# Last cross attention: another order of the work on four engines, with the quantisation as one run

## The chip, the cores and the metric

The kernel runs on one core of a Trainium2 chip. The metric is the device time of one execution in microseconds; the median of three executions of the kernel before is 2060.47 us (2056.3 to 2063.51). One execution was profiled. In the text TensorE is PE (its weight loads PEld), VectorE DVE, ScalarE ACT, GpSimd POOL, and SyncE SP.

## The reference

The input is 32 batches of 112 rows by 256, with a context of 375 rows by 192 for each. Four sublayers follow one another, each added to the residual: a cross attention with 16 heads, a block of causal attention and eight experts (two for each row), a second cross attention with 8 heads of 64, and a linear layer whose input and weight are rounded to a small grid in blocks of 32. The stage of this change computes the last two, and for each batch:

```
n   = layernorm(x)                                  # 112 x 256
q   = n @ Wq          # 112 x 512
k   = ctx @ Wk ; v = ctx @ Wv                        # 375 x 512
p   = softmax(q_h k_h^T / 8)  for 8 heads
x   = x + concat_h(p_h v_h) @ Wo + bo
xq  = round_to_grid(layernorm(x) / s) * s            # s: per 32 columns, max|.| / 7.5
out = x + xq @ Wd^T + bias
```

## The kernel before

The stages are `cross_first`, `self_attention`, `experts` and `cross_last`, one after the other. The change is in `cross_last` alone, whose PE work begins at about 1396 us of the profiled execution and lasts to the end. Each engine has a function `step(b, par)` that lists, in an order written out by hand, what the engine does in the step of batch b; `over_batches` unrolls the first and the last steps and puts the steady ones in a loop of two batches. Engines run their own queue in order, and semaphores tie them together. Work of neighbouring batches is mixed: a PE step of the kernel before holds batches b to b-3.

The eight heads are four pairs ("units" 0 to 3). The work of one batch, with its line in the kernel before:

- PE: turning of the normalised rows xn (L1797), q (L1782), four tiles of k and three chunks of v (L179), scores of a unit (`pe_scores`, L99), turning of a unit's probabilities (`pe_turn`, L105), values of a unit (`pe_values`, L111), output product (L1802), turning of the quantised rows xd (L1797), last product (L1807).
- ACT: copies kT, qT, v, xT, oT, xdT out of PSUM, rounded copies kH and qH, the exponentials (`act_exp`, L131) and the copy of turned probabilities (`act_spread`, L127). There is one kT and one qT; kH, qH, kL and qL have two buffers.
- DVE: maximum of a unit's scores (`dve_max`, L116), `dve_normalise` of a unit (reciprocal L119 and two multiplications L123), `mix` (two L1687, which add the experts' rows), moments and application of two norms (L152, L166), the residual add x (L1725), the output add fo (L1733), and `quantise`, whose 13 instructions (L1180 to L1195, each waiting for the one ahead) were cut in three parts by CUT.
- POOL: differences kL (four tiles) and qL, `context_high` (a small add and two casts, L1491 and L1493) and `context_low` (L1499), the square roots of the norms (`pool_rstd`, L159 and L161), sums xb and xf, and `fetch` (two copies of indices L1476, a small add, two indirect DMAs L1482).

PSUM has eight banks: `quad` (four), `turned` (two), `out` and `proj`. In the kernel before, the output product and the last product both write `quad[3]`, the first in columns 0 to 255 and the second in 256 to 511, and `proj` takes k of tile 3 and v of chunk 2. Scores of units 0 and 2 take `quad[0:2]`, those of 1 and 3 `quad[2:4]`. A semaphore wait stands ahead of each reuse of a bank.

Of the kernel before, what the change touches and what calls it, by code (L numbers as in the profile page):

```python
# [21 lines left out]
T = 112  # L22
# [1362 lines left out]
def cross_last(nc, mem, ctx_t, w, residual, out):  # L1385
# [5 lines left out]
    with ExitStack() as ctx:  # L1391
# [62 lines left out]
        def emit(block):  # L1454
# [17 lines left out]
            def _(pool):  # L1472
# [50 lines left out]
                def step(b, par):  # L1523
                    if exists(b) and not (isinstance(b, int) and b == 0):
                        context_high(b, par)
                    if exists(b) and not (isinstance(b, int) and b == 0):
                        context_low(b, par)
                    if exists(b - 1):
                        pool.wait_ge(k_high, 4 * b - 1)
                        pool.tensor_tensor(kL[1 - par][:, 2, :], kT[:, 2, :], kH[1 - par][:, 2, :], ALU.subtract).then_inc(k_ready, 1)  # L1530
                    if exists(b - 1):
                        pool.wait_ge(k_high, 4 * b - 2)
                        pool.tensor_tensor(kL[1 - par][:, 1, :], kT[:, 1, :], kH[1 - par][:, 1, :], ALU.subtract).then_inc(k_ready, 1)
                    if exists(b - 3):
                        norm_f.pool_rstd(pool, b - 3)
                    if exists(b + 1):
                        norm.pool_rstd(pool, b + 1)
                    if exists(b - 3):
                        pool.wait_ge(x_ready, b - 2)
                        wait(pool, f_ready, b - 4)  # L1540
                        pool.tensor_tensor(xf[1 - par][:, :], row(residual, b - 3), bf[0:T, :], ALU.add).then_inc(xf_ready, 1)
                    if exists(b - 1):
                        pool.wait_ge(k_high, 4 * b)
                        pool.tensor_tensor(kL[1 - par][:, 3, :], kT[:, 3, :], kH[1 - par][:, 3, :], ALU.subtract).then_inc(k_ready, 1)
                    if exists(b - 1):
                        pool.wait_ge(mixed, 2 * b)
                        wait(pool, x_ready, b - 2)
                        pool.tensor_tensor(xb[1 - par][:, :], row(residual, b - 1), bo[0:T, :], ALU.add).then_inc(xb_ready, 1)
                    if exists(b + 4) and not (isinstance(b, int) and b + 4 == 0):
                        fetch(b + 4, par)  # L1550
                    if exists(b):
                        pool.wait_ge(k_high, 4 * b + 1)
                        pool.tensor_tensor(kL[par][:, 0, :], kT[:, 0, :], kH[par][:, 0, :], ALU.subtract).then_inc(k_ready, 1)
                    if exists(b):
                        pool.wait_ge(q_high, b + 1)
                        pool.tensor_tensor(qL[par][:, :, :], qT[:, :, :], qH[par][:, :, :], ALU.subtract).then_inc(q_ready, 1)  # L1556

                over_batches(pool, step, 4, 3, 6, 4)

            @block.scalar  # L1560
            def _(act):
# [7 lines left out]
                def step(b, par):  # L1569
                    if exists(b - 2):  # L1570
                        act.wait_ge(core.max_ready, 4 * b - 5)
                        wait(act, core.turned_ready, 4 * b - 10)
                        core.act_exp(act, 1)
                    if exists(b - 1):
                        act.wait_ge(k_mm, 4 * b - 2)
                        wait(act, k_ready, 4 * b - 7)
                        act.activation(kT[:, 0, :], psum["turned"][:, 0, :][:, 0:CTXE], ACT.Copy).then_inc(k_whole, 1)
                    if exists(b - 1):
                        act.wait_ge(k_mm, 4 * b - 3)
                        wait(act, k_ready, 4 * b - 6)  # L1580
                        act.activation(kT[:, 2, :], psum["turned"][:, 1, :][:, 0:CTXE], ACT.Copy).then_inc(k_whole, 1)
                    if exists(b - 1):
                        act.wait_ge(k_whole, 4 * b - 3)
                        wait(act, core.scores_ready, 4 * b - 11)
                        act.activation(kH[1 - par][:, 0, :], kT[:, 0, :], ACT.Copy).then_inc(k_high, 1)
                    if exists(b - 2):
                        act.wait_ge(core.turned_ready, 4 * b - 7)
                        wait(act, core.values_ready, 4 * b - 8)
                        core.act_spread(act, 0)
                    if exists(b - 2):  # L1590
                        act.wait_ge(core.max_ready, 4 * b - 4)
                        wait(act, core.turned_ready, 4 * b - 8)
                        core.act_exp(act, 3)
                    if exists(b - 2):
                        act.wait_ge(v_mm, 3 * b - 3)
                        wait(act, core.values_ready, 4 * b - 12)
                        act.activation(v[par][:, 0, :], psum["quad"][:, 0, :][0:KC, 0:INNER], ACT.Copy).then_inc(v_ready, 1)
# [535 lines left out]
```

## Time and profile before

| what | value |
|---|---|
| median of three executions | 2060.47 us |
| the profiled execution, its span | 2061.1 us, 2059.3 us |
| busy PE, PEld, DVE, ACT, POOL over the span | 94%, 81%, 66%, 53%, 46% |
| mean granted clock of TensorE | 0.967 of full speed |
| steady step of the last stage (1988.98 to 2008.90) | 19.92 us |
| last PE work, last DVE work | 2056.5 us, 2056.9 us |

The busy shares are means over four stages and say little about the last one. There one asks for a stretch in its middle, for the chain of waits of that stretch, and for the order in time of each engine. A row of the chain of waits gives start, length, and the engine with tile and line; a row of the order in time gives start, length, engine, line, operation, tiles and shape, with "xN" for N neighbours of one kind merged, whose length is from the first start to the last end.

### The profile page before, as it was taken

To read this page: it belongs to the slowest core of one execution; us is meant where nothing else is said; L and a number is where in the kernel's file an instruction comes from. 1 tells how busy PE (TensorE), PEld (TensorE's weight loads), DVE (VectorE), ACT (ScalarE), POOL (GpSimd) and SP (SyncE) were. 2 spreads that over 40 slices of the span, in tenths; PEclk is the share of its full clock that TensorE was granted. 3 is DMA by queue.
4 is the path that set the end of the run, shared out by engine and by line. 5 is a ranking of instruction groups with operands and counts; after the bars stand their busy time and mean duration, and the time that the engine had idled before them with its cause. 6 is when DMAs were issued, how large, how long until landed. Compare 5 with 4: busy or idle time off the path is not lost.

```text
span 2059.3 us, 59915 instructions
## 1 busy us (share of the span) xinstructions
PE 1942.2 (94%) x20383; PEld 1661.7 (81%) x20384; DVE 1359.1 (66%) x3326; ACT 1086.2 (53%) x2530; POOL 944.6 (46%) x1587
## 2 busy tenths in 40 slices
PE   7999999998899889869999999988999999999996
PEld 5888888887677677659999999977888888888885
DVE  6787888885475665654333333325888888888886
ACT  3555555554465665633222223326777777777773
POOL 4655656563254555540000000027776767667651
PEclk9999999999798998979999999999999999999998
DMA  8233232330350000021111111131111111111100
GB/s 225 86 97 98 83 111 83 101 97 2 140 186 18 22 18 22 18 84 31 36 36 38 36 36 38 36 99 42 42 33 39 38 33 41 30 42 38 28 15 10
DMA packets 98083, 118.87 MB, mean 58 GB/s; under 512 B 9442, under 2 KB 90466, under 8 KB 97890
## 3 DMA queue, kind: packets, MB, share of 16 engines
q1 hardware_dynamic: 91874, 103.32, 16.3%
q0 software_dynamic: 6144, 14.69, 2.4%
q8 instruction: 40, 0.66, 0.1%
q14 instruction: 25, 0.20, 0.0%
HBM read 67.26 MB, written 50.72 MB: 57 GB/s over the span
## 4 chain that ended last, share of the span: by engine, by line
PE 83%; DVE 6%; ACT 4%; another core or an unknown queue 2%; issue 2%; POOL 1%; DMA 1%; DVEq 0%; ACTq 0%; SPq 0%; POOLq 0%
PE ps_quad L1360 11%; PE ps_out L1375 10%; PE ps_proj L179 10%; PE ps_quad L530 5%; PE ps_quad L179 5%; PE ps_turned L105 4%; PE ps_quad L99 4%; PE ps_out L111 4%; PE ps_out L538 3%; PE ps_turned L179 3%; DVE w L988 3%; PE ps_quad L1782 3%; PE ps_quad L1802 3%; ACT w L811 2%; PE ps_turned L1079 2%
## 5 line engine op out<-in xcount | busy, mean ns | idle before, releaser
L1279 ACT ACTIVATE e_act_T<-ps_quad,fc_b 128x128 f32<-128x128 f32 x504 | 137.2, 384 | 313.3 <-PE ps_quad L1360 313.3
L1360 PEld LDWEIGHTS ps_quad<-e_xT,e_w_now 128*128 128x128 f32 x2016 | 234.6, 192 | 7.7 <-DVE e_xT L1319 3.9
L1360 PE MATMUL ps_quad<-e_xT,e_w_now 128*128 128x128 f32 x2016 | 235.7, 275 | 3.4 <-DVE e_xT L1319 3.4
L1375 PE MATMUL ps_out<-w,e_act_T 128*128 x1008 | 228.1, 379 | 0.8 <-DVE e_y L1327 0.8
L361 ACT ACTIVATE a_probsT<-ps_quad 125x1792 f32<-125x1792 f32 x96 | 160.0, 1666 | 100.6 <-PE ps_quad L530 100.6
L1504 POOL MEMSET c_cT<- 128x2 f32 x2 | 0.1, 102 | 460.6 <-DMA c_wk<-in_L_xattn_Wk 460.6
L1375 PEld LDWEIGHTS ps_out<-w,e_act_T 128*128 128x128 f32 x1008 | 186.6, 190 | 24.0 <-issue 1.2
L1316 DVE COPY e_w_now<-w 128x2048 f32 (+1 forms) x63 | 77.3, 1227 | 191.8 <-PE ps_quad L1360 188.5
L123 DVE TENSOR_SCALAR c_probs<-c_probs,c_recip 112x375 f32<-112x375 f32 x256 | 165.7, 688 | 4.6
L131 ACT ACTIVATE c_probs<-ps_quad,c_negmax 112x375 f32<-112x375 f32 x256 | 144.6, 572 | 26.3 <-DVE c_negmax L116 25.7
L116 DVE TENSOR_REDUCE c_negmax<-ps_quad 112x2 f32<-112x750 f32 x128 | 116.9, 934 | 51.3 <-PE ps_quad L99 48.2
L418 DVE TENSOR_REDUCE a_negmax<-ps_turned 112x2 f32<-112x750 f32 x128 | 120.2, 939 | 33.9 <-PE ps_turned L516 33.7
L127 ACT ACTIVATE c_probsT<-ps_turned 125x672 f32<-125x672 f32 x128 | 93.6, 732 | 83.8 <-PE ps_turned L105 83.8
L416 DVE TENSOR_REDUCE a_negmax<-ps_quad 112x4 f32<-112x1500 f32 x64 | 110.2, 1722 | 36.5 <-PE ps_quad L516 36.5
L988 DVE TENSOR_TENSOR w<-ps_quad,s_causal_t 112x1792 f32<-112x1792 f32 x32 | 64.8, 2025 | 81.7 <-remote 48.1
L105 PE MATMUL ps_turned<-ident,c_probs 112*125 112x112 f32 x768 | 107.1, 275 | 2.0 <-DVE c_probs L123 1.1
L105 PEld LDWEIGHTS ps_turned<-ident,c_probs 112*125 112x125 f32 x768 | 98.1, 188 | 13.1 <-issue 9.7
L1327 DVE TENSOR_TENSOR e_y<-ps_out,e_b 128x256 f32<-128x256 f32 x63 | 26.8, 425 | 118.9 <-PE ps_out L1375 118.9
L1556 POOL TENSOR_TENSOR c_qL<-c_qT,c_qH 128x448 fp32r<-128x448 f32 x32 | 36.9, 1152 | 117.6 <-ACT c_qH L1605 113.8
L356 ACT ACTIVATE a_kT<-ps_proj,a_bk 128x376 f32<-128x376 f32 x64 | 36.8, 575 | 100.8 <-PE ps_proj L179 100.8
L538 PE MATMUL ps_out<-a_probsT,a_v 125*32 125x112 f32 x3072 | 88.8, 265 | 0.0
L538 PEld LDWEIGHTS ps_out<-a_probsT,a_v 125*32 125x32 f32 x3072 | 73.5, 112 | 13.4 <-issue 13.4
(346 smaller groups left out, 5540.3 us busy)
## 6 DMA issues: line engine op xcount, KB each, us to landing
slots<-a_zeros SPq DMA_DIRECT2D x60, 512.0 KB, 5.0
a_cT<-in_ctx_t SPq DMA_DIRECT2D x32, 375.0 KB, 3.5
c_cT<-in_ctx_t SPq DMA_DIRECT2D x32, 375.0 KB, 3.2
w<-in_fc_t SPq DMA_DIRECT2D x2, 4096.0 KB, 19.0
w<-in_fc_t SPq DMA_DIRECT2D x8, 1024.0 KB
e_xg<-slots SPq DMA_DIRECT2D x63, 128.0 KB, 2.0
slots<-e_y SPq DMA_DIRECT2D x63, 128.0 KB, 1.7
out<-c_fo SPq DMA_DIRECT2D x32, 112.0 KB, 1.9
```

Of the source, the lines that this page charges most:

```text
L105: last = pe.transpose(self.turned[:, j, c * T:(c + 1) * T], self.probs[u][:, j, c * self.chunk:(c + 1) * self.chunk], ident[0:T, 0:T])
L116: dve.tensor_reduce(self.negmax[:, u, :], self.scores[u % 2], AX, ALU.max, negate=True).then_inc(self.max_ready, 1)
L123: last = dve.tensor_scalar(p, p, self.recip[:, u, j:j + 1], None, ALU.mult)
L131: last = act.activation(self.probs[u][:, j, :], self.scores[u % 2][:, j, :], ACT.Exp, bias=self.negmax[:, u, j:j + 1], accum_out=self.sums ...
L179: last = pe.matmul(dst, left, right, start=(i == 0), stop=(i == len(terms) - 1))
L361: act.activation(probsT[:, 2 * i:2 * i + 2, :, :].rearrange("p c r x -> p r c x"), quad[0:KC, :, 0:2 * HALF].rearrange("p r (c x) -> p r c ...
L418: dve.tensor_reduce(rows[:, 2 * half:2 * half + 2, 0], plain[0:T, :, 0:CTX], AX, ALU.max, negate=True)\
L538: last = pe.matmul(outs[32 * r:32 * r + 32, at:at + T], v[of][:, c, 8 * t + 2 * r + e, :], probsT[:, 3 * t + c, r, e * T:(e + 1) * T], sta ...
L988: dve.tensor_tensor(probsT.rearrange("p r (h t) -> p r h t", h=4), quad[0:T, :, 0:4 * T].rearrange("p r (h t) -> p r h t", h=4), causal_t[ ...
L1279: last = act.activation(act_T[par][:, c * TILE:(c + 1) * TILE], hidden[par][:, c // 4, (c % 4) * TILE:(c % 4 + 1) * TILE], ACT.Gelu, bias= ...
L1360: last = pe.matmul(hidden[par][:, c // 4, (c % 4) * TILE:(c % 4 + 1) * TILE], w1_now[:, k, c * 128:(c + 1) * 128], xT[par][:, k, :], start ...
L1375: last = pe.matmul(y_ps[:, 0:D], act_T[1 - par][:, c * TILE:(c + 1) * TILE], w2[:, bass.ds(e, 1), c, :].rearrange("p a d -> p (a d)"), sta ...
```

## The change

The list of each engine is rewritten; no instruction of the computation is added or dropped, and the amount of matrix work for a batch is the same. What differs in order:

| engine | order of one step after the change (batch in brackets) |
|---|---|
| PE | turn2(b-1), xn(b+1), last(b-3), scores0(b), scores1(b), out(b-2), turn3(b-1), q(b+1), scores2(b), scores3(b), values 3, 0, 1, 2 (b-1), v1(b), k0(b+1), k1(b+1), v2(b), turn0(b), k3(b+1), k2(b+1), turn1(b), xd(b-2), v0(b) |
| DVE | normalise1(b), apply_f(b-2), quantise(b-2) in one run, normalise2(b), apply(b+2), normalise3(b), mix(b+3), max0(b+1), max1(b+1), fo(b-2), x(b-1), moments(b+3), moments_f(b-1), normalise0(b+1), max3(b+1), max2(b+1) |
| POOL | rstd_f(b-2), xf(b-2), xb(b), qL(b+1), fetch(b+4), rstd(b+2), kL0(b+1), kL1(b+1), context_high(b+2), kL2(b+1), kL3(b+1), context_low(b+2) |
| PE before | xn(b), turn3(b-2), scores2, scores1 (b-1), values 2, 3, 1, 0 (b-2), k2, k0 (b), v0(b-1), scores3(b-1), turn0(b-1), q(b), k3, k1 (b), turn1(b-1), out(b-2), xd(b-3), scores0(b), last(b-3), turn2(b-1), v1, v2 (b) |

The banks change with it: the output product and the last product now write `proj`, and so do q and tile 0 of k. The DVE add fo now also waits for the output product, since both lie in one bank, and q waits for x and fo. On ACT the copy oT (after the values) stands ahead of qH. On POOL `fetch` stands behind qL. The core of the diff:

```diff
 # PE
+                    if exists(b - 3):
+                        pe.wait_ge(xdT_ready, b - 2)
...
+                        last_product(proj)
+                    if exists(b):
+                        pe.wait_ge(q_ready, b + 1)
+                        pe.wait_ge(k_ready, 4 * b + 1)
...
+                        scores(par, 0)
...
+                        scores(par, 1)
                     if exists(b - 2):
...
+                        pe.wait_ge(o_ready, b - 1)
...
+                        out_product(proj)
+                    if exists(b - 1):
+                        pe.wait_ge(core.probs_ready, 4 * b)
...
+                        core.pe_turn(pe, 3, ident)
+                    if exists(b + 1):
+                        pe.wait_ge(xT_ready, b + 2)
...
+                        if exists(b - 2) or exists(b - 3):
+                            if exists(b - 2):
+                                wait(pe, x_ready, b - 1)
+                            if exists(b - 3):
+                                wait(pe, f_ready, b - 2)
...
+                        q_product(proj)
 # DVE
-                    if exists(b - 4):
-                        quantise(b - 4, 2)
...
-                    if exists(b - 3):
-                        quantise(b - 3, 0)
...
-                    if exists(b - 3):
-                        quantise(b - 3, 1)
...
+                    if exists(b):
+                        dve.wait_ge(core.exp_ready, 4 * b + 2)
+                        core.dve_normalise(dve, 1, 4 * b + 2)
                     if exists(b - 2):
+                        norm_f.dve_apply(dve, b - 2, xq[:, :], row(residual, b - 2))
+                        dve.wait_ge(norm_f.rows_ready, b - 1)
                     if exists(b - 2):
+                        quantise(b - 2, 0)
+                    if exists(b - 2):
+                        quantise(b - 2, 1)
+                    if exists(b - 2):
+                        quantise(b - 2, 2)
+                    if exists(b):
+                        dve.wait_ge(core.exp_ready, 4 * b + 4)
+                        core.dve_normalise(dve, 2, 4 * b + 3)
...
+                    if exists(b - 2):
+                        dve.wait_ge(f_mm, b - 1)
+                        dve.wait_ge(xf_ready, b - 1)
+                        if exists(b - 1):
+                            dve.wait_ge(op_mm, b)
+                        wait(dve, f_out[par], 8 * (b - 2 - (par)))
+                        dve.tensor_tensor(fo[par][:, :], proj[0:T, D:2 * D], xf[par][:, :], ALU.add).then_inc(f_ready, 1)
+                    if exists(b - 1):
+                        dve.wait_ge(op_mm, b)
+                        wait(dve, f_mm, b - 1)
+                        dve.wait_ge(xb_ready, b)
+                        dve.tensor_tensor(row(residual, b - 1), proj[0:T, 0:D], xb[1 - par][:, :], ALU.add).then_inc(x_ready, 1)
 # POOL
+                    if exists(b + 1):
+                        pool.wait_ge(q_high, b + 2)
+                        pool.tensor_tensor(qL[1 - par][:, :, :], qT[:, :, :], qH[1 - par][:, :, :], ALU.subtract).then_inc(q_ready, 1)
                     if exists(b + 4) and not (isinstance(b, int) and b + 4 == 0):
                         fetch(b + 4, par)
...
+                    if exists(b + 2):
+                        norm.pool_rstd(pool, b + 2)
+                    if exists(b + 1):
+                        pool.wait_ge(k_high, 4 * b + 5)
+                        pool.tensor_tensor(kL[1 - par][:, 0, :], kT[:, 0, :], kH[1 - par][:, 0, :], ALU.subtract).then_inc(k_ready, 1)
...
+                    if exists(b + 2) and not (isinstance(b, int) and b + 2 == 0):
+                        context_high(b + 2, par)
```

## Rows read from the trace of the kernel before

**Rows 1.** Busy time by stretch: length, PE, PEld, DVE, ACT, POOL, clock, DMA, GB/s.
```profile
1700.00:1720.00 20.00, 20.00 (x164) 17.29 (x163) 17.73 (x44) 14.47 (x37) 14.02 (x22) 1.00 0.13 36
```

**Rows 2.** The chain of waits, steady stretch: start, length, engine, tile, line.
```profile
1988.98 0.71 PE ps_quad L99 x6
1989.68 0.84 PE ps_turned L105 x6
1990.52 1.79 PE ps_quad L1782 x16
...
1994.04 0.64 PE ps_turned L105 x6
...
1996.61 0.70 PE ps_quad L99 x6
1997.31 1.05 PE ps_quad L1807 x4
...
2002.17 1.21 PE ps_quad L99 x12
...
2008.90 0.71 PE ps_quad L99 x6
```

**Rows 3.** DVE in order of time, in one steady step.
```profile
1704.03 1.78 DVE L116 TENSOR_REDUCE c_negmax<-ps_quad 112x2 f32<-112x750 f32 x2
1705.73 0.15 DVE L119 RECIPROCAL c_recip<-c_sums 112x2 f32<-112x2 f32 x1
...
1711.29 0.15 DVE L119 RECIPROCAL c_recip<-c_sums 112x2 f32<-112x2 f32 x1
1711.48 0.74 DVE L123 TENSOR_SCALAR c_probs<-c_probs,c_recip 112x375 f32<-112x375 f32 x2
1712.14 0.42 DVE L1191 TENSOR_TENSOR c_mx_d<-c_mx_q,c_mx_t 112x256 f32<-112x256 f32 x1
...
1720.92 0.43 DVE L1733 TENSOR_TENSOR c_fo<-ps_quad,c_xf 112x256 f32<-112x256 f32 x1
1721.27 1.09 DVE L1687 SCALAR_TENSOR_TENSOR residual<-c_got,gate,residual 112x256 f32 x2
1722.28 0.41 DVE L166 TENSOR_SCALAR c_xq<-residual,c_norm_f_moments,c_norm_f_rstd 112x256 f32 x1
```

**Rows 4.** The chain of waits, last 30 us.
```profile
2031.19 1.95 PE ps_quad L1802 x8
...
2034.99 0.42 DVE residual L1725
...
2037.88 0.43 DVE c_mx_scale L1180
...
2043.13 0.42 PE ps_turned L1797 x2
...
2045.20 0.42 DVE residual L1725
```

**Rows 5.** DVE and POOL in order of time, where both read SBUF together.
```profile
1714.51 1.63 DVE L123 TENSOR_SCALAR c_probs<-c_probs,c_recip 112x375 f32<-112x375 f32 x2
1716.24 2.10 DVE L123 TENSOR_SCALAR c_probs<-c_probs,c_recip 112x375 f32<-112x375 f32 x2
...
1714.79 1.14 POOL L1556 TENSOR_TENSOR c_qL<-c_qT,c_qH 128x448 fp32r<-128x448 f32 x1 [3.83 <-ACT c_qH L1605]
1716.13 0.93 POOL L1493 CAST c_cH<-c_cT 128x376 fp32r<-128x376 f32 x2
1717.14 2.05 POOL L1499 TENSOR_TENSOR c_cL<-c_cT,c_cH 128x376 fp32r<-128x376 f32 x2
...
1406.51 2.15 DVE L1687 SCALAR_TENSOR_TENSOR residual<-c_got,gate,residual 112x256 f32<-112x256 f32 x2
```

**Rows 6.** The chain of waits, first 40 us of the stage.
```profile
1387.23 0.33 POOL c_index L1476 x2
...
1390.43 0.33 POOL c_index L1476 x2
```

More of the change, by code:

```diff
@@ L1523, in step @@
                 def step(b, par):
[L1524 to L1530, printed above, removed]
@@ L1542, in step @@
[L1542 to L1548, printed above, removed]
+                    if exists(b - 2):
+                        norm_f.pool_rstd(pool, b - 2)
@@ new lines, in step @@
+                    if exists(b - 2):
+                        pool.wait_ge(x_ready, b - 1)
+                        wait(pool, f_ready, b - 3)
+                        pool.tensor_tensor(xf[par][:, :], row(residual, b - 2), bf[0:T, :], ALU.add).then_inc(xf_ready, 1)
+                    if exists(b):
+                        pool.wait_ge(mixed, 2 * b + 2)
+                        wait(pool, x_ready, b - 1)
+                        pool.tensor_tensor(xb[par][:, :], row(residual, b), bo[0:T, :], ALU.add).then_inc(xb_ready, 1)
@@ L1560, in _ @@
+                    if exists(b + 1):
+                        pool.wait_ge(k_high, 4 * b + 8)
+                        pool.tensor_tensor(kL[1 - par][:, 3, :], kT[:, 3, :], kH[1 - par][:, 3, :], ALU.subtract).then_inc(k_ready, 1)
+                    if exists(b + 2) and not (isinstance(b, int) and b + 2 == 0):
+                        context_low(b + 2, par)
+                over_batches(pool, step, 4, 2, 4, 4)
             @block.scalar
@@ L1669, in _ @@
+                    if exists(b + 1):
+                        act.wait_ge(k_mm, 4 * b + 8)
+                        wait(act, k_ready, 4 * b + 3)
+                        act.activation(kT[:, 2, :], psum["quad"][:, 0, :][:, 0:CTXE], ACT.Copy).then_inc(k_whole, 1)
+                over_batches(act, step, 1, 3, 6, 2)
             @block.vector
@@ new lines, in step @@
+                    if exists(b + 2):
+                        wait(dve, xT_mm, b + 2)
+                        norm.dve_apply(dve, b + 2, xn[:, :], row(residual, b + 2))
+                    if exists(b):
+                        dve.wait_ge(core.exp_ready, 4 * b + 3)
+                        core.dve_normalise(dve, 3, 4 * b + 4)
+                    if exists(b + 3):
+                        mix(b + 3, 1 - par)
+                    if exists(b + 1):
+                        dve.wait_ge(core.scores_ready, 4 * b + 5)
@@ L2053, in cross_last @@
+                over_batches(pe, step, 1, 3, 6, 2)
     return emit
```

626 lines of the change are left out of this document (277 added, 349 removed).

## The prediction

> **What bounds the kernel now.** I read the busy time by stretch first. In the last stage PE is busy for the whole of a 20 us stretch at full granted clock, DVE for 17.7 us of it, ACT and POOL for 14 to 14.5 [rows 1]. So PE sets the pace, but DVE has little over 2 us to spare. The chain of waits confirms it: in the steady part it stays on PE from group to group, and the same group (lone scores of unit 3) comes again after 2008.90 - 1988.98 = 19.92 us [rows 2]. That is the step to be compared. Only in the last 30 us does the chain leave PE: two quantisations follow each other there, that of batch 30 and that of batch 31, each between a residual add and the next [rows 4]. Then I read DVE and POOL in order of time, because the order of DVE is what changes most, and because some DVE groups are far longer in one place than in another [rows 3, 5].
>
> **PE alone.** The matrix work is the same, so only what lies between groups can change. Scores of one unit alone cost 0.70 and 0.71 us, two units in a row 1.21 [rows 2]. Before, a step has one pair and two lone units; after, two pairs: 2 x 1.21 against 1.21 + 1.41, a gain of 0.20. A group after scores also pays: the turn behind lone scores takes 0.84, another turn 0.64 [rows 2], so 0.20. Before, that is paid by a turn and, by a share I can't separate, by the last product (1.05 with its wait for xdT); after, by the output product alone. That gains 0 to 0.25; I take 0.15. The floor of PE falls by 0.35 to 19.57.
>
> Against this stands one new wait. q now writes the bank out of which DVE reads fo and x, and between the output product and q there is only one turn, 0.64 [rows 2]. The output product's results are there 1.95 us after its start [rows 4], some 0.2 us after the next group could begin. Then fo, 0.35 to the next DVE instruction [rows 3], x 0.42 [rows 4], and two hand-overs of some 0.05. So x is done about 2.8 us after the start of the output product, where q could begin at 1.75 + 0.64 = 2.4. With the first weight load of q no longer hidden I take 0.45 (0.3 to 0.6). Behind q on PE stands everything else, so it is paid in full. If nothing else binds, a step takes 19.57 + 0.45 = 20.02: 0.10 more than before.
>
> **DVE as a ring.** The new wait ties DVE and PE into a ring, from one x to the next: x releases q, q and the second pair of scores release max3, and DVE then runs its list down to the next x. Its length, without any disturbance:
>
> - x to the end of scores 3: hand-over 0.1, q 1.79, a pair 1.21 [rows 2], results some 0.15 later: 3.25. Both moments and normalise0 (about 2 us) lie inside it.
> - max3 and max2: 1.70 for two (1705.73 - 1704.03) [rows 3]; max0 and max1 again 1.70.
> - three normalisations: 0.85 each (1712.14 - 1711.29) [rows 3]: 2.55.
> - the two norms' applications: 0.41 and a gap, 0.45 each [rows 3]: 0.90.
> - quantise in one run, from its first instruction to the turn of its result on PE: 2043.13 - 2037.88 = 5.25 [rows 4].
> - mix: 1.01 (1722.28 - 1721.27) [rows 3]; fo 0.35 and x 0.42: 1.78 together.
>
> The sum is 3.25 + 3.40 + 2.55 + 0.90 + 5.25 + 1.78 = 17.13. The ring fits under PE's 20.02 as long as disturbances take less than 2.9 us.
>
> **What disturbs DVE.** Two normalising multiplications take 0.74 where POOL does nothing [rows 3]. With qL of POOL running beside them they take 1.63, and with two casts and the first context difference 2.10 [rows 5]: losses of 0.89 and 1.36. The second multiplication starts when the POOL instruction ends; the two engines take turns. The two mixing instructions, which read two SBUF tiles, take 2.15 in the same company [rows 5] against 1.01: 1.14 lost. Maxima, moments and what reads PSUM are not stretched. So one DVE instruction that meets a long POOL instruction loses some 0.6 to 0.9 us.
>
> Now what lies beside what. The first instruction of quantise comes 3.15 + 1.70 + 0.85 + 0.45 = some 6.2 us after q begins. POOL's qL waits for qH, and qH now stands on ACT behind oT, which waits for the end of the values, 5.5 us after q's start; two copies of half a microsecond later qL starts, at 6.7, into the quantisation. Next on POOL is fetch, whose indirect DMAs leave DVE alone as far as the trace shows, some 3.2 us [rows 6]: the middle of quantise is covered. Then come the square root of a norm, kL0, kL1, the casts and kL2, from about 12 to 17 us after q. Quantise ends near 12.5, so DVE has normalise2, the application, normalise3 and mix in just this stretch, all of which can be stretched. In the kernel before, the three parts of quantise lie where POOL is waiting or issuing DMAs, and of the normalisations only two meet long POOL work.
>
> The count: qL against a multiplication of quantise 0.89; kL0, kL1 and the casts against normalise2, the application or normalise3, three times 1.36 / 2 = 0.68; mix once 0.57; the small POOL instructions (index copies, square roots) 0.4. Together 3.9. From below: if POOL's late instructions fall beside maxima and moments, only qL, one kL and small ones are left, 2 us. From above: every one of them takes its turn against DVE, kL2 against the second mix (0.57) and the application as well (0.68) and a square root (0.25): 5.4. I take 3.9, because each long POOL instruction in that stretch then costs DVE once, as it does in [rows 5]. The step: 17.13 + 3.9 = 21.03, 1.11 more than before. A late normalise2 also holds turn2, first on PE in the next step, but a PE that waits for DVE anyway pays that once.
>
> By the Trainium skill, page "SBUF — State Buffer", section "Who interferes with whom", a DVE instruction contends with POOL when it reads two SBUF inputs or runs in a two-port mode, and whoever starts first holds the shared pair for its whole length. No row here shows a tensor_tensor of quantise beside long POOL work. If these did not contend, the 0.89 and half of the 0.4 would go, and the step would be 19.9; the mix row speaks for the rule.
>
> **The ends.** At the start, POOL's fetch of batch 3 (3.2 us [rows 6]) and a square root stand ahead of the norm of batch 1 and behind qL(0); PE waits for it some 3 us, but then has less to wait for, as xn(0) is no longer behind two mixes. I take +1 (0 to 3). At the end, x(30) to x(31) takes 2045.20 - 2034.99 = 10.21 us [rows 4]; out(31) now stands behind last(30) on PE and fo(30) ahead of x(31) on DVE, which adds 1.95 [rows 4] and 0.35 [rows 3]. x(30) itself comes some 0.2 later, as quantise(29) is late in a step without q and k. Together +3.5.
>
> **The sum** against the profiled execution (2061.1, span 2059.3; 0.6 above the median): 28 full steps x 1.11 = 31.1, ends 3.5: 2061.1 + 34.6 = 2095.7, so 2096. Its own range, with losses of 3.2 to 4.7: 2076 to 2118.
>
> **Rivals.**
>
> - POOL and DVE miss each other (losses under 2.9). Then PE sets the step, 20.02: 28 x 0.10 + 3.5 = 6.3, 2067. For it: the quantisation's middle lies beside fetch, and PE is seamless before [rows 1]. Against: four POOL instructions of 1 us come just when normalise2 to mix do.
> - Faster: the full 0.45 is gained between PE's groups, q finds its bank free and DVE keeps up, so 19.47; the start costs 1, the end nothing: 2061.1 - 12.6 + 1 = 2049.5. It decides from the point at which x is done within 0.7 us of the output product's end. For it: DVE is free when that product ends. Against: both adds start only after it and their lengths are known.
> - Taking turns throughout, losses of 5.4: a step of 22.53, 28 x 2.61 + 3.5 = 76.6, 2138. This is also what the skill's page says where it has the loser blocked for the whole instruction. Against: in the rows the loser loses part of it, as it comes late.
>
> **How the numbers follow.** Chances: the forecast 0.42, the faster one 0.18, PE's pace 0.20, turns throughout 0.20. A measurement tells about 0.3% from no change, 2054.3 to 2066.7. Faster than that holds most of the faster case, 0.16; within it half of PE's pace and a rest, 0.13; slower 0.71. The range, 2050 to 2132, leaves out half of each outer case.
>
> **What would show it.** DVE busy or waiting for POOL for nearly the whole step, and PE with two waits a step: q for x (or fo), turn2 for a normalisation. A step over 20.5 us. Multiplications L123 with a mean over 0.7 us and a quantise instruction (L1181 or L1183) stretched by qL; mix stretched. Pairs of scores at 1.21. At the end, out(31) behind last(30). It would be wrong if PE stayed seamless, or if DVE still waited a microsecond for scores 0.

## The result, and the profile after

The changed kernel takes 2083.8 us (median of ten executions, 2077.71 to 2089.39) against 2060.07 us of the kernel before on the same chip: a ratio of 1.0118, with a 95% interval of 1.0098 to 1.0138. It is slower by 1.2%. The forecast was 2096 with a range of 2050 to 2132, and its own range for the likeliest case 2076 to 2118. The profiled execution has a span of 2082.0 us, 22.7 more than before.

To see where these went I cut the last stage at three points that all traces have: the first copy of indices on POOL (the stage's start), the add of x for batches 0 and 28, and the end. The starts of these rows, subtracted:

| | start to x(0) | x(0) to x(28) | a step | x(28) to the end | whole stage |
|---|---|---|---|---|---|
| before | 56.9 | 557.4 | 19.91 | 60.8 | 675.1 |
| after | 59.9 | 572.8 | 20.46 | 66.1 | 698.8 |
| difference | +3.0 | +15.4 | +0.55 | +5.3 | +23.7 |

So two thirds are in the steps, and over 8 us at the ends. The stages ahead, which are the same in both, end within a microsecond of each other in these two executions.

Busy time by stretch in the kernel after (columns as in [rows 1]), one stretch in the middle and the last two:

```profile
1700.00:1720.00 20.00, 19.31 (x163) 16.96 (x161) 17.80 (x43) 13.62 (x36) 13.61 (x22) 1.00 0.12 33
2040.00:2060.00 20.00, 13.67 (x101) 11.20 (x100) 13.10 (x40) 8.00 (x18) 1.43 (x3) 0.91 0.02 7
2060.00:2082.00 22.00, 8.54 (x20) 5.19 (x20) 8.35 (x24) 0.71 (x2) 1.43 (x3) 0.58 0.04 10
```

PE, busy for all of the same stretch before [rows 1], now stands for 0.7 us of it. At the end PE is busy for less than half of the time, and the granted clock is 0.58 of full speed.

The chain of waits over one step, where [rows 2] had PE from end to end:

```profile
1709.11 0.42 DVE residual L1747
...
1709.62 2.01 PE ps_proj L1784 x16
1711.63 1.24 PE ps_quad L99 x12
...
1716.78 1.09 DVE c_mx_t L1183
...
1725.11 1.22 DVE residual L1687
...
1727.54 1.27 DVE c_negmax L116 x2
...
1729.57 0.42 DVE residual L1747
...
1730.08 2.01 PE ps_proj L1784 x16
```

It goes from x to q, the two groups of scores, and then down DVE's list to the next x: 20.46 us from one to the other. That is the ring that the prediction described. What PE waits for in a step stands in the waits of the stretch 1500 to 1900 (engine and line, what it waited for, us in total, times, longest):

```profile
PE ps_proj L1784 <- DVE residual L1747: 13.8, 20, 0.8
```

q is the only group that PE waits for. From the start of turn3 to that of q it takes 1.50 us where 0.64 would do [rows 2], so PE loses 0.86 a step. Without that its groups take 20.47 - 0.86 = 19.61.

DVE and POOL in order of time in that step, to be held against [rows 3, 5]:

```profile
1712.89 1.78 DVE L116 TENSOR_REDUCE c_negmax<-ps_quad 112x2 f32<-112x750 f32 x2 [1.42 <-PE ps_quad L99]
...
1716.78 1.08 DVE L1183 TENSOR_TENSOR c_mx_t<-c_xq,c_mx_inv 112x256 f32<-112x256 f32 x1
...
1721.85 1.36 DVE L123 TENSOR_SCALAR c_probs<-c_probs,c_recip 112x375 f32<-112x375 f32 x2
...
1723.64 1.47 DVE L123 TENSOR_SCALAR c_probs<-c_probs,c_recip 112x375 f32<-112x375 f32 x2
1725.03 2.59 DVE L1687 SCALAR_TENSOR_TENSOR residual<-c_got,gate,residual 112x256 f32 x2
...
1716.42 1.16 POOL L1536 TENSOR_TENSOR c_qL<-c_qT,c_qH 128x448 fp32r<-128x448 f32 x1 [3.46 <-ACT c_qH L1629]
...
1721.69 0.97 POOL L1543 TENSOR_TENSOR c_kL<-c_kT,c_kH 128x376 fp32r<-128x376 f32 x1
1723.88 1.01 POOL L1546 TENSOR_TENSOR c_kL<-c_kT,c_kH 128x376 fp32r<-128x376 f32 x1 [1.21 <-ACT c_kH L1577]
...
1725.10 0.94 POOL L1493 CAST c_cH<-c_cT 128x376 fp32r<-128x376 f32 x2
```

Each long DVE instruction has its POOL instruction beside it: the quantisation's multiplication (0.43 in the last steps, where POOL is idle) has qL, normalise2 kL0, normalise3 kL1, mix the casts and kL2. The losses are 0.65, 0.62, 0.73 and 1.50 (against 0.74 for two multiplications and 1.09 for mix [rows 3]), 3.5 us together. On the page of the profile the multiplications L123 have a mean of 572 ns, where the prediction's sign was over 0.7 us and the kernel before had 688. In the stretch 1500 to 1900 one of them takes 0.40 undisturbed; their mean there was 706 ns before the change and is 575 after. With eight to a step, DVE lost some 2.4 us a step to POOL on them alone before the change, while PE stood for nothing [rows 1].

The end of the chain, to be held against [rows 4]:

```profile
2052.98 0.41 DVE residual L1747
...
2061.11 0.65 PE ps_quad L1799 x2
...
2062.20 2.05 PE ps_proj L1809 x4
2064.24 3.19 PE ps_proj L1804 x8
2067.96 0.41 DVE residual L1747
```

x(30) to x(31) takes 14.98 us instead of 10.21. out(31) stands behind last(30), as predicted, but both are also longer than the same groups were in full clock (1.12 and 1.95): PE had stood still for 4.7 us, and from 2061 to 2067.5 the granted clock was 0.54 of full speed.

The clock fell once more near the end, between x(29) and x(30). There the kernel after and the run with fillers on PE below have the same instructions and the same idle times of PE, none over 0.91 us. In the execution of the kernel after the granted clock was 0.52 from 2046.4 to 2049.9, and x(29) to x(30) took 17.05 us; in that of the other run it stayed at 1.00, and the same stretch took 15.45. One turn in each:

```profile
2048.16 1.44 PE L105 MATMUL ps_turned<-ident,c_probs 112*125 112x112 f32 x6
2044.81 0.81 PE L105 MATMUL ps_turned<-ident,c_probs 112*125 112x112 f32 x6
```

So 1.6 us of the column "x(28) to the end" can come and go without any edit; why the clock fell in one execution and not in the other is open.

### The profile page after: what moved, and what is told of

It reads as the page before. It is cut to its first block, busy times and chain, and to the rows that moved or that the text cites. A ratio compares the mean times of both kernels' runs of the same rounds, so it can differ in the third digit from the quotient of the medians.

```text
span 2082.0 us, 60086 instructions
## 1 busy us (share of the span) xinstructions
PE 1940.5 (93%) x20383; PEld 1670.9 (80%) x20384; DVE 1372.2 (66%) x3326; ACT 1073.8 (52%) x2530; POOL 939.7 (45%) x1587
## 4 chain that ended last, share of the span: by engine, by line
PE 61%; DVE 23%; issue 7%; ACT 4%; another core or an unknown queue 3%; DVEq 1%; POOL 1%; DMA 1%; ACTq 0%; SPq 0%; POOLq 0%
PE ps_quad L1360 10%; PE ps_out L1375 10%; PE ps_proj L179 7%; PE ps_quad L530 5%; PE ps_proj L1784 3%; DVE c_negmax L116 3%; PE ps_out L538 3%; DVE w L988 3%; DVE c_probs L123 3%; ACT w L811 2%; PE ps_quad L99 2%; PE ps_turned L1079 2%; PE ps_out L1070 2%; DVE residual L1687 2%
## 5 line engine op out<-in xcount | busy, mean ns | idle before, releaser
L123 DVE TENSOR_SCALAR c_probs<-c_probs,c_recip 112x375 f32<-112x375 f32 x256 | 135.8, 572 | 4.6
L105 PEld LDWEIGHTS ps_turned<-ident,c_probs 112*125 112x125 f32 x768 | 103.8, 189 | 9.6 <-issue 1.3
L1784 PE MATMUL ps_proj<-c_xT,c_wq 128*128 128x112 f32 x512 | 66.9, 286 | 19.3 <-DVE residual L1747 18.9
```

The source lines that it names most:

```text
L105: last = pe.transpose(self.turned[:, j, c * T:(c + 1) * T], self.probs[u][:, j, c * self.chunk:(c + 1) * self.chunk], ident[0:T, 0:T])
L123: last = dve.tensor_scalar(p, p, self.recip[:, u, j:j + 1], None, ALU.mult)
L1784: last = pe.matmul(to[:, t * T:(t + 1) * T], wq[:, k, t * 128:(t + 1) * 128], xT[:, k, :], start=(k == 0), stop=(k == 1))
```

## The experiments

The theory at the outset was the prediction's: a ring through x and q, lengthened because DVE and POOL take turns. The rival was the bare wait of q for the output product, fo and x, with DVE in time. Steps are means of q to q over 24 steady batches: 19.95 before, 20.47 after. The ratio is to runs of the kernel before beside it, whose median lay between 2054.8 and 2062.6; the two columns on the right are as above.

| run | time, us | ratio to before (95%) | step | start to x(0) | x(28) to the end |
|---|---|---|---|---|---|
| q behind the scores | 2074.68 | 1.0039 to 1.0076 | 19.96 | 65.1 | 65.8 |
| mix early | 2130.4 | 1.0311 to 1.0348 | 22.18 | 60.6 | 64.5 |
| fo early | 2103.61 | 1.0159 to 1.0216 | 21.11 | 60.2 | 65.1 |
| POOL cut short | 2077.74 | 1.0061 to 1.0099 | 20.27 | 60.0 | 64.6 |
| POOL short, late wait last | 2070.72 | 0.9975 to 1.014 | 20.13 | 60.0 | 64.5 |
| output product early | 2065.8 | 1.0001 to 1.0036 | 19.79 | 60.2 | 67.3 |
| the same, POOL short | 2058.71 | 1.0007 to 1.0041 | 19.79 | 58.4 | 66.8 |
| start: fetch last | 2086.55 | 1.0098 to 1.0139 | 20.47 | 60.3 | 66.2 |
| end: other order | 2081.11 | 1.0079 to 1.0113 | 20.47 | 60.6 | 59.1 |
| end: fillers on PE | 2082.96 | 1.0092 to 1.0137 | 20.47 | 61.9 | 65.2 |
| both ends | 2074.46 | 1.0044 to 1.0088 | 20.47 | 59.3 | 56.3 |
| both ends, output product early | 2056.47 | 0.9955 to 0.9993 | 19.79 | 59.4 | 59.9 |

### q behind the second pair of scores

```diff
-                        q_product(proj)
                         scores(par, 2)
...
                         scores(par, 3)
+                        q_product(proj)
```

> One part moved: the product q(b+1) goes from ahead of scores 2 and 3 to behind them, so that x no longer stands between the output product and the second pair of scores. Theory (DVE's list from one x to the next is a ring through q, stretched by POOL; DVE waits 1.4 us a step for scores 3 in it): the ring is cut, DVE's own work is about 19.05 us a step, PE's groups 19.6; a step of 19.6 to 19.8 us instead of 20.47, no wait of q, 28 x 0.75 = 21 us less: about 2063 us. Rival (DVE's total work with its losses is what bounds, wherever q stands): a step of about 20.4, time 2080 to 2084. Rival (PE's groups themselves became longer): the step stays and PE has no wait.

The ring is cut: PE waits for x no more, and the step falls by half a microsecond. It does not reach 19.6, and the start is 5 us longer. The chain of waits of this run shows the new term:

```profile
1706.86 1.21 PE ps_quad L99 x12
...
1710.63 1.40 PE ps_quad L99 x12
1712.02 1.97 PE ps_proj L1784 x16
```

Scores 2 and 3 write the banks of scores 0 and 1, so they wait for those exponentials. With q between them that wait was covered; now this pair takes 1.40 where the other takes 1.21, and twice in 20 steps a wait for them takes another 0.5 to 0.7 us. The mean step is 0.35 us over the expected floor; 0.2 of that lies in this pair and 0.13 in the turn ahead of it (0.77 to the start of the pair, where 0.64 was enough ahead of others). So the direction holds, and the expected size doesn't.

### mix ahead of apply_f

```diff
+                        mix(b + 3, 1 - par)
                         norm_f.dve_apply(dve, b - 2, xq[:, :], row(residual, b - 2))
...
                         core.dve_normalise(dve, 3, 4 * b + 4)
-                        mix(b + 3, 1 - par)
```

> One part moved on DVE: mix(b+3) from behind normalise3 to ahead of apply_f, where POOL waits for qH. Same instructions, same banks, same wait of q. Theory (ring lengthened by DVE and POOL taking turns): mix costs 1.0 instead of 2.5 us, the first multiplication of the quantisation comes after qL and takes 0.42 instead of 1.08; the lateness of DVE in the wait of q (about 0.43 of 0.86 us) goes, step about 20.0 us, 28 x 0.43 = 12 us less: about 2072 us. Rival (the bare hand-over from output product to fo, x and q is the whole wait, DVE is in time anyway): no change, 2084 us, step 20.47. Rival (losses only move to other instructions of DVE): step unchanged, mix short but normalisations or quantisation longer by as much.

No theory expected some 47 us more than the kernel after. Groups of DVE in the stretch 1500 to 1900, with the mean in ns:

```profile
L166 DVE TENSOR_SCALAR c_xq<-residual,c_norm_f_moments,c_norm_f_rstd 112x256 f32 x19 | 24.9, 1313 | 0.0
L1193 DVE TENSOR_TENSOR c_mx_d<-c_mx_d,c_mx_magic 112x256 f32<-112x256 f32 x18 | 21.2, 1178 | 0.6
L1687 DVE SCALAR_TENSOR_TENSOR residual<-c_got,gate,residual 112x256 f32 x36 | 17.3, 481 | 2.4
```

mix is short now, as expected (two times 0.48). But apply_f meets qL and takes 1.31 instead of 0.41, and kL0 meets the quantisation (1.18 instead of 0.43). The quantisation ends later by mix and these, and its end has a due time of its own, which the waits of the same stretch show:

```profile
PE ps_quad L1799 <- DVE c_xd L1195: 24.0, 18, 1.4
```

The turning of xd, for which PE never waited in the kernel after, now holds PE for over a microsecond in every step, and the wait of q stays (0.67). The step becomes 22.18. This run says nothing against the ring, but it shows that DVE's list has a second end that must be in time.

### fo ahead of max0

```diff
+                        dve.tensor_tensor(fo[par][:, :], proj[0:T, D:2 * D], xf[par][:, :], ALU.add).then_inc(f_ready, 1)
                         core.dve_max(dve, 0)
...
-                        if exists(b - 1):
-                            dve.wait_ge(op_mm, b)
-                        dve.tensor_tensor(fo[par][:, :], proj[0:T, D:2 * D], xf[par][:, :], ALU.add).then_inc(f_ready, 1)
...
+                            wait(pe, f_ready, b - 2)
                         out_product(proj)
```

> One part moved on DVE: fo(b-2) from behind max1 to ahead of max0, without its wait for the output product; the output product waits for fo instead. Theory (DVE itself is late, so only the sum of its work counts): step unchanged at 20.4 to 20.5 us, time 2081 to 2086 us. Rival (it is fo's wait for the output product and its 0.35 us between that product and q that cost): 0.35 us a step less, 28 x 0.35 = 10 us: about 2074 us.

Both expectations missed: it is 20 us slower than the kernel after. Its waits give the reason:

```profile
PE ps_proj L1802 <- DVE c_fo L1734: 23.9, 19, 1.3
```

The output product waits 1.3 us for fo, which stands behind mix on DVE: mix ends some 0.9 us after the point at which PE could start that product, and fo adds 0.4. In the kernel after this lateness runs beside the output product; here the two follow each other. The wait was moved to a worse place, so the run doesn't tell the theories apart.

### POOL's differences cut short

```diff
-kL[1 - par][:, 0, :], kT[:, 0, :], kH[1 - par][:, 0, :]
+kL[1 - par][:, 0, 0:8], kT[:, 0, 0:8], kH[1 - par][:, 0, 0:8]
...
-qL[1 - par][:, :, :], qT[:, :, :], qH[1 - par][:, :, :]
+qL[1 - par][:, :, 0:8], qT[:, :, 0:8], qH[1 - par][:, :, 0:8]
```

> POOL's differences kL and qL are made on 8 columns of each row only (the rest of the low parts is left out as zeros, set once before the stage, which costs some 6 us at its start); order and waits are those of the changed kernel. Theory (POOL's long instructions stretch DVE's): the multiplication of the quantisation 0.42 us instead of 1.08, normalise2 and normalise3 0.85 instead of 1.5, mix still some 0.5 to 1 longer for the casts; step 19.9 to 20.1 us instead of 20.47, what is left over 19.6 being the hand-over through fo and x. Rival (DVE is in time, the wait of q is the hand-over alone): step stays at 20.4 to 20.5 though DVE's instructions are shorter. Rival (no contention): DVE's instructions keep their lengths.

This is the run that weighs the two causes. The means of its DVE groups (1500 to 1900):

```profile
L123 DVE TENSOR_SCALAR c_probs<-c_probs,c_recip 112x375 f32<-112x375 f32 x156 | 57.8, 413 | 2.8
...
L1690 DVE SCALAR_TENSOR_TENSOR residual<-c_got,gate,residual 112x256 f32 x38 | 18.3, 482 | 2.5
```

The losses are gone, all 3.5 us of them (575 and 1212 ns in the same stretch of the kernel after). Still the step falls by no more than 0.20, to 20.27, and q still waits. PE and DVE in order of time around it:

```profile
1723.25 1.98 PE L1807 MATMUL ps_proj<-c_wo,c_oT 128*112 128x256 f32 x8
1725.07 0.81 PE L105 MATMUL ps_turned<-ident,c_probs 112*125 112x112 f32 x6
1726.41 0.78 PE L1787 MATMUL ps_proj<-c_xT,c_wq 128*128 128x112 f32 x5 [0.54 <-DVE residual L1750]
```

```profile
1725.56 0.42 DVE L1745 TENSOR_TENSOR c_fo<-ps_proj,c_xf 112x256 f32<-112x256 f32 x1 [0.92 <-PE ps_proj L1807]
1725.90 0.41 DVE L1750 TENSOR_TENSOR residual<-ps_proj,c_xb 112x256 f32 x1
```

DVE is in time now: it stands 0.92 us for the output product. That product ends at 1725.23, fo begins 0.33 later, x 0.34 after fo, and x's end to q is another 0.10. The whole way from the product's start to q is 3.16 us, where the groups between need 1.82 + 0.64 = 2.46. So the bare hand-over costs 0.67 a step on average, and DVE's lateness, with all its losses, adds 0.2. The rival carries most of the step.

### The late wait put last

fo waits for four things ahead of its start: the last product, xf, the output product and its own buffer, in this order in the code. The late one is the third. With short differences as above:

```diff
+                        wait(dve, f_out[par], 8 * (b - 2 - (par)))
+                        dve.wait_ge(xf_ready, b - 1)
                         dve.wait_ge(f_mm, b - 1)
-                        dve.wait_ge(xf_ready, b - 1)
                         if exists(b - 1):
                             dve.wait_ge(op_mm, b)
-                        wait(dve, f_out[par], 8 * (b - 2 - (par)))
```

> POOL's differences on 8 columns as before (the rest of the low parts left out as zeros), and fo's four waits in another order: the one for its buffer (against a register) and the ones for xf and the last product first, the one for the output product last. Theory (in the run with short differences fo starts 0.33 us after the output product's end, because further waits stand behind the one that comes late; at the very end of the stage, where all others are passed, it is 0.03): fo follows within 0.05 to 0.15, q waits about 0.45 instead of 0.67, step 20.0 to 20.1 instead of 20.27, 5 us less than that run. Rival (0.33 is what the hand-over from PE to DVE takes by itself in this place): step 20.27, no change.

fo now starts 0.14 us after the product's end in every step of the stretch. In the run above it was 0.23 and some 0.32 by turns (once 0.56), 0.29 in the mean. q waits 0.52, and the step is 20.13, shorter by 0.14. So about half of that gap was the waits behind the late one. Three executions can't tell the 2070.72 from 2077.74; the trace does.

### The output product early

```diff
                         last_product(proj)
+                        out_product(proj)
                         scores(par, 0)
                         scores(par, 1)
-                        out_product(proj)
 # DVE
+                        dve.tensor_tensor(fo[par][:, :], proj[0:T, D:2 * D], xf[par][:, :], ALU.add).then_inc(f_ready, 1)
+                        dve.tensor_tensor(row(residual, b - 1), proj[0:T, 0:D], xb[1 - par][:, :], ALU.add).then_inc(x_ready, 1)
                         core.dve_max(dve, 0)
                         core.dve_max(dve, 1)
-                        dve.tensor_tensor(fo[par][:, :], proj[0:T, D:2 * D], xf[par][:, :], ALU.add).then_inc(f_ready, 1)
-                        dve.tensor_tensor(row(residual, b - 1), proj[0:T, 0:D], xb[1 - par][:, :], ALU.add).then_inc(x_ready, 1)
```

> Two groups moved, no work changed: on PE the output product goes from behind scores 1 to directly behind the last product; on DVE fo and x go ahead of max0 and max1. So two groups of scores and a turn (some 1.85 us) lie between the output product and q, instead of one turn (0.64). Theory after the first runs (most of what a step lost is the bare hand-over from the output product through fo and x to q, 0.67 us of the 0.86 that q waits, as the run with POOL's differences cut short still waits 0.67; the lateness of DVE from sharing with POOL adds 0.2): no wait of q, step 19.6 to 19.8 us, 28 x 0.75 = 21 us less than 2083.8: about 2063 us. Rival (the prediction's: DVE's list with its losses is the ring that bounds, 20.45): step 20.3 to 20.5, time 2080 to 2085, q still waiting for x.

As the theory has it: the step is 19.79, PE is busy for the whole of the stretch, and DVE still loses what it lost before (busy time by stretch, then the DVE groups of 1500 to 1900):

```profile
1700.00:1720.00 20.00, 20.00 (x166) 17.53 (x165) 18.46 (x45) 14.16 (x38) 14.30 (x22) 1.00 0.15 37
```

```profile
L123 DVE TENSOR_SCALAR c_probs<-c_probs,c_recip 112x375 f32<-112x375 f32 x162 | 87.5, 581 | 2.9
...
L1687 DVE SCALAR_TENSOR_TENSOR residual<-c_got,gate,residual 112x256 f32 x40 | 48.2, 1206 | 2.7
L1183 DVE TENSOR_TENSOR c_mx_t<-c_xq,c_mx_inv 112x256 f32<-112x256 f32 x20 | 22.7, 1134 | 0.7
```

With DVE as slow as that, the step is shorter than before the change. The same order with POOL's differences cut short closes the question:

> The order with the output product, fo and x early, and POOL's differences on 8 columns (the rest of the low parts left out as zeros). Theory (with the hand-over covered, the time that DVE loses to POOL costs little; what is left is the wait of scores 2 and 3 for the exponentials of units 0 and 1, some 0.2 us): step 19.55 to 19.7 instead of 19.79. Rival (DVE's losses still set the pace in that order): step 19.3 or less.

The step is 19.79 again, though DVE now stands 3.5 us a step for the output product. Neither expectation met this: with the hand-over covered, the losses cost nothing at all, and the 0.2 us that scores 2 and 3 still wait isn't DVE's lateness. DVE, ACT and PE in order of time in this run tell what they wait for:

```profile
1714.06 0.42 DVE L1744 TENSOR_TENSOR residual<-ps_proj,c_xb 112x256 f32 x1
1714.40 1.77 DVE L116 TENSOR_REDUCE c_negmax<-ps_quad 112x2 f32<-112x750 f32 x2
...
1717.56 0.21 ACT L131 ACTIVATION_READ_ACCUMULATOR c_probs<-ps_quad,c_negmax 112x1 f32 x1
...
1718.02 0.43 PE L99 MATMUL ps_quad<-c_kH,c_qH 64*112 64x376 f32 x2
```

max0 stands directly behind x, the exponentials of units 0 and 1 run back to back behind max0, and scores 3 begin 0.25 us after the last of them, in all 20 steps of the stretch of both runs. So this order has a chain of its own, from the output product through fo, x, max0 and the exponentials to scores 3, and the pair takes 1.46 us instead of 1.22. In the run with DVE's losses fo hardly ever stands for the output product, here it stands 3.45 us a step: with its losses DVE comes just in time.

### The start

```diff
+                    if isinstance(b, int) and b == -1:
+                        norm.pool_rstd(pool, b + 2)
                         pool.tensor_tensor(qL[1 - par][:, :, :], qT[:, :, :], qH[1 - par][:, :, :], ALU.subtract).then_inc(q_ready, 1)
-                        fetch(b + 4, par)
...
                         context_low(b + 2, par)
+                    if isinstance(b, int) and b == -1:
+                        fetch(b + 4, par)
```

> Only the first steps on POOL change: in step -1 the square root of batch 1 goes ahead of qL(0), and fetch(3) to the end of the step. Theory (PE stands 3.9 us at the start for the norm of batch 1, which stands behind qL(0) and fetch(3) on POOL, and its clock falls there): 3 to 5 us less, about 2080 us; steps unchanged. Rival (fetch(3) and the norm are needed as early for another reason, or PE then waits as long for kL or scores): 2083 to 2085 us.

The rival holds. PE's first gap goes, but another comes 15 us later, as the chain of waits shows:

```profile
1418.91 3.05 issue
1421.96 1.95 DVE c_xn L166
```

The norm of batch 2 now stands on POOL behind fetch(3), qL(1) and fetch(4). From the stage's start to x(0) it takes 60.3, about as in the kernel after (59.9).

### The end: another order, and fillers

```diff
 # PE, step 32: ahead of xd(30) (in step 33 it goes)
+                        out_product(proj)
 # DVE, step 32: x(31) directly behind quantise(30); fo(30) behind quantise(31)
```

> Only the last steps change: out(31) goes ahead of xd(30) and last(30) on PE, x(31) directly behind quantise(30) on DVE, fo(30) behind quantise(31). Theory (between x(30) and x(31) the chain runs through quantise(30), xd(30), last(30) and out(31), 14.98 us; the last two and fo need not be in it): x(31) comes when quantise(30) ends, 2061.1 instead of 2067.96, some 6.5 us less: about 2077 us. Rival (the chain is quantise after quantise on DVE and the rest is beside it): less than 2 us. Rival (with PE idle for longer its clock falls further, and the last groups take more): 3 us or less.

PE in order of time:

```profile
2062.35 1.98 PE L1809 MATMUL ps_proj<-c_wo,c_oT 128*112 128x256 f32 x8 [0.64 <-ACT c_oT L1625]
2066.39 0.41 PE L1804 MATMUL ps_quad<-ident,c_xd 112*128 112x112 f32 x2 [2.06 <-DVE c_xd L1195]
2067.25 1.12 PE L1814 MATMUL ps_proj<-wf_t,c_xdT 128*112 128x256 f32 x4 [0.45 <-ACT c_xdT L1581]
2074.38 0.63 PE L1804 MATMUL ps_quad<-ident,c_xd 112*128 112x112 f32 x2 [6.01 <-DVE c_xd L1195]
```

out(31) runs beside the quantisation of batch 30, x(30) to x(31) takes 7.99 instead of 14.98, and the end is 7.0 us shorter. The median moved by only 2.7: in the profiled execution the stages ahead, which are unchanged, ended 4.6 us later than in that of the kernel after. Over all profiled executions the stage starts between 1377.6 and 1389.0, and why is open. For that reason the stage's parts in the table are the better measure of an edit of some microseconds.

```diff
+                        for i in range(34 if b == NB else 64):
+                            pe.transpose(psum["turned"][:, 0, 0:128], ident[:, :], ident[:, :])
                         turn_rows(psum["quad"][:, 3, :], xd, xdT_mm)
```

> Added work only: 34 turnings of a 128 x 128 tile into a free bank ahead of xd(30), and 64 ahead of xd(31), which fill PE's idle time beside the two last quantisations; their results are not used. Theory (PE's clock falls in these gaps, so last(30), out(31), xd and last(31) take 2.05, 3.19, 0.64 and 2.05 us instead of 1.13, 1.95, 0.36 and 1.13): these lengths come back, 3 to 3.6 us less, about 2080.5 us. Rival (the fillers don't hold the clock, or themselves stand in the way of xd): no change or 1 to 3 us more.

```profile
2057.74 1.12 PE L1809 MATMUL ps_proj<-wf_t,c_xdT 128*112 128x256 f32 x4 [0.45 <-ACT c_xdT L1581]
2058.70 1.89 PE L1804 MATMUL ps_proj<-c_wo,c_oT 128*112 128x256 f32 x8
```

The lengths come back: last 1.12 instead of 2.05, out(31) 1.89 instead of 3.19, at a granted clock of 1.00 from 2053 to 2060. From x(28) to the last fo it is 57.9 us instead of 63.3. Of these 5.4 us, 1.6 lie between x(29) and x(30), ahead of the first filler, where the clock didn't fall this time; the fillers are worth the other 3.7, close to the forecast. But 64 more stand behind the very last product, 7.15 us of which most comes after the end of all other work, so the run as a whole gained nothing. The next run has none there.

### Both ends, and everything together

> The changed kernel with both ends mended and its steps left alone: at the start the norm of batch 1 and fetch(3) go ahead of qL(0) on POOL, where it waits for qH (fetch stays early, unlike in the run that put it last); at the end out(31) and x(31) as in the run with the other order of the end, and 12 and 48 fillers on PE ahead of xd(30) and xd(31), none behind last(31). Theory (of the 23 us lost, 8 are at the ends): end -7 for the order and -1.5 for the clock, start -3: 2083.8 - 11.5 = 2072; steps 20.47 as before. Rival (the start is bound elsewhere, as it was when fetch came late): 2075.

The end takes 56.3 instead of 66.1, so -9.8 where 8.5 was expected; 1.6 of it is again the clock between x(29) and x(30), so the edits gave 8.2. The start takes 59.3 instead of 59.9, where 3 us less were expected, so the rival holds there. Runs whose start is not changed take 59.9 to 61.9, so not even these 0.6 are shown to be a gain. The time is 2074.46, 9 us less than the kernel after with the same steps.

> The same ends, and the output product with fo and x put early as in that run alone (steps of 19.79 us). Theory (steps and ends are separate terms that add): 2065.8 - 11.5 = about 2054, faster than the kernel before (2061) by 0.3%. Rival (terms overlap, or the end of this order has no slack to give): 2058 to 2062, no difference.

2056.47 us, a ratio of 0.9974 to the kernel before (0.9955 to 0.9993). The stage takes 673.7 us, 1.4 less than before and 25 less than after the change; the steps and the ends add as expected, but for 3.6 us of the end (59.9 against 56.3), where x(29) to x(30) takes 19.5 with this order and 15.4 without it. There the granted clock fell too (0.91 in the mean over that stretch, against 1.00), so how much of it is the order isn't shown. The rest of the 4.6 us by which the medians differ lies in stages that both kernels share, so I count 1.4 us as the gain. These are single executions, and starts that no edit touched differ by 2 us, so it is hardly more than none.

## Why the prediction was right, and where its steps were off

Direction and range hold, and 2083.8 lies in the likeliest case's own range. Two terms of the sum were mis-sized, with opposite signs: the steps by 28 x (1.11 - 0.55) = 16 us too much, the ends by 5 us too little. That the time fell inside the likeliest case's range is in part luck: the ring was there, but it was not what most of the lost time hung on.

- **PE's floor.** The number is right, 19.57 forecast and 19.61 measured, in part by luck. Scores gave 0.18 (forecast 0.20) and turns 0.21 (0.15 for all groups behind scores). But, from the start of a group to that of the next, q is 0.22 longer and the output product 0.09, while xd is 0.16 and k and v 0.09 shorter. None of these four was in the forecast floor, and they all but cancel.
- **The new wait of q.** Too small: 0.45 forecast (0.3 to 0.6), 0.67 measured with DVE in time. The failed step is the hand-over from the output product to fo, taken as 0.05 and measured as 0.29 in the mean; the late wait put last brought it to 0.14. PE's pace would thus have been 20.28, not 20.02. This is the mechanism that carries most of the step, and the prediction had it as a rival at 0.10 a step.
- **DVE as a ring.** The ring is there, at 20.46 instead of 21.03. Its undisturbed part is 16.96 by the measured losses, against 17.13. The losses were 3.5, not 3.9, and otherwise made up: qL cost 0.65 (forecast 0.89), kL0 and kL1 1.35 (three times 0.68 had been counted), mix 1.50 instead of 0.57, as both its instructions met POOL, and the small ones nothing that I could see. One reading behind them was wrong: in [rows 5] the second multiplication doesn't start when qL ends. It starts beside it, at 1714.84, and ends 0.21 after it, less than its own 0.40.
- **What the losses cost.** Here the prediction's reason was mostly wrong, which its number hides. It charged all that the ring had over PE's pace to POOL. But the ring stands only 0.2 above the wait of q alone, so with the losses gone the step falls by 0.2, and with the hand-over covered they cost nothing. The 2.4 us a step that L123 lost before the change cost nothing either. Of the 0.53 lost in a steady step, then, 0.2 is the sharing of SBUF, and 0.33 the hand-over's 0.67 less the 0.34 gained between PE's groups.
- **Who contends.** The Trainium skill, page "SBUF — State Buffer", section "Who interferes with whom", says that a DVE instruction with two SBUF inputs contends with a POOL instruction that reads SBUF. The prediction found no row for a tensor_tensor of the quantisation; the trace of after has it, 1.08 beside qL against 0.43 without, so the trace agrees. (The 19.9 that the prediction gives for the other case lies under its own 20.02 for PE, which would then have been the step.) The same instruction is 1.13 in the run with the output product early, where this costs no time: whether a contention matters is decided by what waits for that engine.
- **A second wait of PE,** turn2 for a normalisation, isn't in the trace: only q waits. Two more signs were missed: a step over 20.5, narrowly (20.46), and L123 over 0.7 (0.57).
- **The ends.** +3.5 forecast, +8.3 measured. The start's +3.0 is at the end of its bounds of 0 to 3; its cause is open, as moving the norm on POOL gave 0.6 us at most, less than unchanged starts differ by (59.9 to 61.9). At the end +2.3 for x(31) became 4.8, because the prediction priced last(30) and out(31) at full clock, and behind an idle PE the granted clock was 0.54 in the mean, nearly all of it at the lower of its two levels (1.2 GHz). Between x(29) and x(30) it was +0.4, 17.05 against 16.62; with the clock that didn't fall it would have been 15.45, or 1.2 less than before.
- **Rivals.** The faster one needed x within 0.7 us of the output product's end; with DVE in time x ends 1.08 after it (1726.31 - 1725.23).

## What to carry to other kernels

Where two engines hand a bank to each other within a step, price the bare hand-over by itself (product, adds, the next product) before counting what else makes one of them late: of two rings of nearly the same length, mending one gives no more than the difference. Put such a product so far ahead that other groups cover the way back, and check every other due time on the engine whose list is moved. At the end of a kernel, price PE's groups at the clock that it is granted after standing idle, and let the next batch's product run beside the long work of the other engine.

## What the runs showed of the hardware

- Waits that stand behind the one that comes last cost time of their own: fo began 0.29 us in the mean after the output product's end with a wait against a register behind the late one, and 0.14 with the late one last.
- An fp32 tensor_scalar with one SBUF input is stretched too (apply_f 1.31 instead of 0.41 beside qL).
- After 2.1 us without work PE still ran xd in 0.41 and last in 1.12 us; after 4.7 and 6.0 us xd took 0.65 and 0.63, the next last product 2.05. Small turnings that nobody reads held the clock at 1.00: 0.41 and 1.12.
- The same instructions with the same idle times of PE, 0.5 to 0.9 us, were granted 0.52 for 3.5 us in one execution and 1.00 in another.
